# Attention of a small transformer tower as one unrolled stage, with four score banks for the first pass and two for the second

## The diff under test

The three stages become one function with one block, in which every loop is unrolled and all counts are constants. Projections of all batches come first. The loads of the first two units are issued after the 7th and the 9th of the 16 stores of parts. The PSUM banks `at` are four of 512 columns instead of two, the banks `bt` two of 512 instead of two of 1024, so that the second pass has 11 steps a unit instead of 6 when causal, 16 instead of 8 otherwise; the projections use the same banks. The output copy goes from VectorE to ScalarE. The sums of a unit go through DRAM and come back spread over 32 partitions each, VectorE inverts that 128 x 512 tile, GpSimd scales the unit's output with it. The output projection runs one row tile of 128 tokens per unit, 8 units behind; the last 8 row tiles come after the loop. The intermediate copy `XS` of the input is gone.

```diff
-def stage_heads(nc, X, V, split_d, w, bias_cols, v_bias, rope):
+def stage_attention(nc, X, Y, V, ident_d, split_d, share_d, w, bias_cols, v_bias, causal, rope=None, out_bias=None):
+    LAG = 8
+        b_steps = [(kt, range(h, h + 1)) for kt in (0, 1) for h in range(AG)]
+        b_steps += [(2, range(0, 2)), (2, range(2, 4)), (3, range(0, 4))]
+    else:
+        b_steps = [(kt, range(h, h + 1)) for kt in range(TB) for h in range(AG)]
-        at = [s.ps(f"at{i}", [P, T]) for i in range(2)]
-        bt = [s.ps(f"bt{i}", [P, 2 * T]) for i in range(2)]
+        EX = [s.sb(f"EX{kt}", [P, AG, T - q0[kt]]) for kt in range(TB)]
+        at = [s.ps(f"at{i}", [P, T]) for i in range(4)]
+        bt = [s.ps(f"bt{i}", [P, T]) for i in range(2)]
         pv = s.ps("pv", [P, T])
+        my = s.ps("my", [P, 2, D])
+        mt = my[:, 1, :].bitcast(BF16).rearrange("p (j t) -> p j t", t=P)
+        yp = my[:, 0, :]
+        pj = [(at[0], at[1]), (at[2], at[3])]
...
         def units(eng, turn):
-            with eng.Fori(0, B - 1) as b:
+            for b in range(B):
                 for hg in range(NG):
                     turn(b, hg)
-            for hg in range(NG):
-                turn(B - 1, hg)
...
# sync
+                def share(k):
+                    if 0 <= k - 2 < U:
+                        u = k - 2
+                        sp.wait_ge(ao_ready, u + 1)
+                        if u >= 2:
+                            sp.wait_ge(share_spread[u % 2], 16 * (u // 2))
+                        sp.dma_start(share_d[u % 2], AO[AD:P:Q4, u % NG, u // NG * T:(u // NG + 1) * T]) \
+                            .then_inc(share_stored[u % 2], 16)
+                    if 0 <= k - 3 < U:
+                        u = k - 3
+                        sp.wait_ge(share_stored[u % 2], 16 * (u // 2 + 1))
+                        if u >= 2:
+                            sp.wait_ge(ao_scaled, u - 1)
+                        sp.dma_start(RB[u % 2][:], share_d[u % 2].unsqueeze(1).to_broadcast([AG, Q4, T])) \
+                            .then_inc(share_spread[u % 2], 16)
...
+                for k in range(4 * B):
+                    store(k)
+                    if k == 6:
+                        load(0, 0)
+                    if k == 8:
+                        load(0, 1)
                 units(sp, turn)
+                for k in range(U, U + 3):
+                    share(k)
# gpsimd, in each unit
+                def scale(u):
+                    pool.wait_ge(inverted, u + 1)
+                    part = AO[:, u % NG, u // NG * T:(u // NG + 1) * T]
+                    pool.tensor_tensor(part, part, RB[u % 2][:], ALU.mult).then_inc(ao_scaled, 1)
# tensor
-                    bank = at[(NA * hg + i) % 2]
-                        pe.wait_ge(a_max, index - 1)
+                    bank = at[index % 4]
+                    if index >= 4:
+                        pe.wait_ge(a_max, index - 3)
...
+                    out_rows(NG * b + hg - LAG)
+                def out_rows(n):
+                    b = n // TB
+                    if n % TB == 0:
+                        pe.wait_ge(ao_scaled, NG * (b + 1))
+                    pe.wait_ge(mt_ready, min(n + LAG + 2, U))
+                    if n:
+                        pe.wait_ge(y_copied, n)
+                    for g in range(NG):
+                        mm = pe.matmul(yp, AO[:, g, n * P:(n + 1) * P], wo[:, g, :],
+                                       start=(g == 0), stop=(g == NG - 1))
+                    mm.then_inc(y_mm, 1)
...
+                for b in range(B):
+                    project(b)
# scalar, in each unit
+                        if i == 0 and u:
+                            copy_out(u - 1)
+                        if i == 1:
+                            take_out(u - 1 - LAG)
# vector
                     for i in range(NA):
-                        if i == NA - TAIL // 2:
-                            copy_out(b, hg)
+                        if i == NA // 2:
+                            invert(NG * b + hg - 3)
                         if ahead:
                             maxima(*ahead, i)
+                def invert(u):
+                    dve.wait_ge(share_spread[u % 2], 16 * (u // 2 + 1))
+                    dve.reciprocal(RB[u % 2][:], RB[u % 2][:]).then_inc(inverted, 1)
```

More of the change, by code:

```diff
@@ L975, in stage_softmax @@
-def stage_softmax(nc, V, AO, split_d, ident_d, causal):
+    n_load = 2 + turned
+    tiles = [(n, half) for half in range(2) for n in range(2)]
+    LAG = 8
     if causal:
@@ L984, in stage_softmax @@
         a_steps += [(qt, range(h, h + 1)) for qt in (2, 3) for h in range(AG)]
-        b_steps = [(0, range(0, 2)), (0, range(2, 4)), (1, range(0, 2)), (1, range(2, 4)),
-                   (2, range(0, 4)), (3, range(0, 4))]
+        b_steps = [(kt, range(h, h + 1)) for kt in (0, 1) for h in range(AG)]
+        b_steps += [(2, range(0, 2)), (2, range(2, 4)), (3, range(0, 4))]
     else:
         a_steps = [(qt, range(h, h + 1)) for qt in range(TB) for h in range(AG)]
-        b_steps = [(kt, range(h, h + 2)) for kt in range(TB) for h in (0, 2)]
+        b_steps = [(kt, range(h, h + 1)) for kt in range(TB) for h in range(AG)]
     NA, NB = len(a_steps), len(b_steps)
@@ L998, in stage_softmax @@
     with ExitStack() as stack:
-        s = Space(nc, stack, "sm" + str(nc.next_id()))
+        s = Space(nc, stack, "at" + str(nc.next_id()))
+        AO = s.sb("AO", [P, NG, B * T])
+        if V is None:
+            V = s.sb("V", [P, NT, D])
+        wo = w["o"]
+        bc = s.sb("bc", [P, 4])
+        bv = s.sb("bv", [P, D])
+        cs = s.sb("cs", [P, 2, T]) if turned else None
+        RA = [s.sb(f"RA{i}", [P, T]) for i in range(2)] if turned else None
+        RS = [s.sb(f"RS{i}", [P, T]) for i in range(2)] if turned else None
+        F = [s.sb(f"F{i}", [P, T]) for i in range(2)]
+        R = [s.sb(f"R{i}", [P, T]) for i in range(2)]
+        parts = [s.sb(f"parts{i}", [P, NP, T], BF16) for i in range(4)]
         ident = s.sb("ident", [P, P])
@@ L1010, in stage_softmax @@
         MT = [s.sb(f"MT{i}", [AG * NP, T], BF16) for i in range(2)]
-        EX = s.sb("EX", [P, TB, AG, T])
-        at = [s.ps(f"at{i}", [P, T]) for i in range(2)]
-        bt = [s.ps(f"bt{i}", [P, 2 * T]) for i in range(2)]
+        EX = [s.sb(f"EX{kt}", [P, AG, T - q0[kt]]) for kt in range(TB)]
+        at = [s.ps(f"at{i}", [P, T]) for i in range(4)]
+        bt = [s.ps(f"bt{i}", [P, T]) for i in range(2)]
         pv = s.ps("pv", [P, T])
-        mt = s.ps("mt", [P, TB, P], BF16)
-        loaded = s.sem("loaded")
+        my = s.ps("my", [P, 2, D])
+        mt = my[:, 1, :].bitcast(BF16).rearrange("p (j t) -> p j t", t=P)
+        yp = my[:, 0, :]
+        pj = [(at[0], at[1]), (at[2], at[3])]
+        vb = [bt[0][:].rearrange("p (j d) -> p j d", d=D), bt[1][:].rearrange("p (j d) -> p j d", d=D)]
+        RB = F
+        U = B * NG
+        loaded = s.sem("loaded")
+        inverted = s.sem("inverted")
+        share_stored = [s.sem(f"share_stored{i}") for i in range(2)]
+        share_spread = [s.sem(f"share_spread{i}") for i in range(2)]
+        ao_scaled = s.sem("ao_scaled")
+        y_mm = s.sem("y_mm")
+        y_copied = s.sem("y_copied")
+        bo_loaded = s.sem("bo_loaded")
+        w_loaded = s.sem("w_loaded")
+        p_mm = s.sem("p_mm")
+        p_free = s.sem("p_free")
+        rotated = s.sem("rotated")
+        f_ready = s.sem("f_ready")
+        high_ready = s.sem("high_ready")
+        rest_ready = s.sem("rest_ready")
+        mid_ready = s.sem("mid_ready")
+        low_ready = s.sem("low_ready")
+        stored = [s.sem(f"stored{i}") for i in range(4)]
+        v_mm = s.sem("v_mm")
+        v_copied = s.sem("v_copied")
         identb_ready = s.sem("identb_ready")
@@ L1052, in load @@
                 def load(b, hg):
-                    sp.wait_ge(b_mm, NB * (NG * b + hg + 1))
+                    u = NG * b + hg
+                    if u >= 4:
+                        sp.wait_ge(b_mm, NB * (u - 3))
+                    if hg < 2:
+                        for i in range(4):
+                            sp.wait_ge(stored[i], 16 * NP * (b + 1))
                     row = 0
@@ L1058, in load @@
                         heads = slice(hg % 2 * AG, (hg % 2 + 1) * AG)
-                        q, k = (split_d[n][ds(b, 1), hg // 2, :, :, heads, :] for n in range(2))
+                        q, k = (split_d[n][b:b + 1, hg // 2, :, :, heads, :] for n in range(2))
                         sp.dma_start(QS[hg][rows, :, :],
@@ L1075, in turn, with store @@
                     maxima(b, hg)
-                sp.dma_start(ident[:], ident_d).then_inc(loaded, 16)
-                load(0, 0)
-                load(0, 1)
+                    share(NG * b + hg)
+                def share(k):
[13 more added lines that the diff above has]
+                            .then_inc(share_spread[u % 2], 16)
+                def store(k):
+                    b, i = divmod(k, 4)
```

(196 more changed lines are left out.)

109 lines of the change are left out of this document (12 added, 97 removed).

## The computation

```python
q, k, v = heads(x @ Wq + bq), heads(x @ Wk + bk), heads(x @ Wv + bv)   # (B, 16, 512, 16)
# two of the stages: q, k = rope(q), rope(k)
att = einsum('bhqd,bhkd->bhqk', q, k) * 16 ** -0.5
# three of the stages: att = where(causal, att, -inf)
att = softmax(att, axis=-1)
y = merge(einsum('bhqk,bhkd->bhqd', att, v)) @ Wo + bo
```

## Baseline

| | |
|---|---|
| time, median of 3 | 4608.37 us |
| profiled execution: its own time / its span | 4610.56 / 4608.6 us |
| mean granted TensorE clock | 0.874 |
| PE busy | 3623.8 us (79%) |
| DVE busy | 2330.3 us (51%) |
| ACT busy | 1307.3 us (28%) |
| POOL busy | 1253.4 us (27%) |
| DMA, mean | 52 GB/s |

### One profiled run, no edit

The page is one execution under the profiler, slowest core; times in us unless marked ns, Lnnn a source line. Parts: engine busy times, 40 slices in busy tenths (PEclk is TensorE's granted clock), DMA queues, the critical chain, the costliest instruction groups (busy, mean ns, idle before and its releaser), DMA issues. The chain is left out here.

```text
span 4608.6 us, 57967 instructions
## 1 busy us (share of the span) xinstructions
PE 3623.8 (79%) x15458; PEld 2173.9 (47%) x15459; DVE 2330.3 (51%) x6780; ACT 1307.3 (28%) x2624; POOL 1253.4 (27%) x2191
## 2 busy tenths in 40 slices
PE   7788888887679789997697595698579659588767
PEld 5255555555534445554344263222434435356445
DVE  0599999997266311113363223475466311278232
ACT  1333333333225211111352111365225212211222
POOL 0388888887021100000211102100021110266000
PEclk9788888888789889998798697799789879799889
DMA  2333333331122010000220401211032030100000
GB/s 92 101 72 71 68 71 69 74 74 37 32 88 77 6 42 21 20 0 26 83 75 13 175 28 44 82 57 33 24 88 77 4 138 23 37 6 0 20 20 19
DMA packets 116692, 240.59 MB, mean 52 GB/s; under 512 B 18195, under 2 KB 83093, under 8 KB 111893
## 3 DMA queue, kind: packets, MB, share of 16 engines
q1 hardware_dynamic: 95556, 200.71, 16.3%
q10 hardware_dynamic: 17874, 29.40, 1.8%
q0 software_dynamic: 3072, 8.39, 0.5%
HBM read 194.41 MB, written 42.21 MB: 51 GB/s over the span
## 5 line engine op out<-in xcount | busy, mean ns | idle before, releaser
L1278 DVE TENSOR_REDUCE sm_MX<-sm_at 128x1 f32<-128x512 f32 (+3 forms) x784 | 487.8, 654 | 227.1 <-PE sm_at L1157 159.4
L597 PEld LDWEIGHTS cell_so<-cell_SQ,cell_ident 128*128 128x128 f32 x2048 | 427.9, 221 | 135.7 <-issue 110.6
L609 PE MATMUL cell_kb<-KN,cell_sel 128*128 128x512 f32 x512 | 344.3, 761 | 181.8 <-DVE cell_T L640 177.4
L597 PE MATMUL cell_so<-cell_SQ,cell_ident 128*128 128x128 f32 x2048 | 479.3, 396 | 5.5 <-POOL cell_SQ L709 5.5
L687 ACT ACTIVATE cell_S<-cell_T 128x128 f32<-128x128 f32 x1024 | 283.7, 277 | 643.1 <-DVE cell_T L647 638.4
L718 POOL TENSOR_TENSOR cell_BS<-cell_S,BT 128x128 f32<-128x128 f32 x1024 | 415.8, 406 | 176.6 <-ACT cell_S L687 116.3
L1260 ACT ACTIVATE sm_EX<-sm_bt 128x1024 f32<-128x1024 f32 (+2 forms) x416 | 371.3, 921 | 271.0 <-PE sm_bt L1176 198.5
L1606 PE MATMUL ex_first<-XT,ex_w 128*128 x896 | 407.5, 599 | 26.4 <-DMA ex_w<-in_e_w 14.3
L1153 PE MATMUL sm_at<-sm_KS,sm_QS 96*128 96x512 bf16 (+3 forms) x1024 | 304.2, 347 | 124.6 <-DMA sm_KS<-split_k 96.9
L219 POOL TENSOR_TENSOR Y<-H,Y 128x1024 f32<-128x1024 f32 x33 | 87.1, 2666 | 1141.9 <-POOLq L1572 828.8
L647 DVE TENSOR_TENSOR cell_T<-cell_BS,cell_T 128x128 f32<-128x128 f32 x1024 | 297.4, 290 | 24.2 <-POOL cell_BS L718 6.1
(11 more groups left out here) (351 smaller groups left out, 5424.1 us busy)
## 6 DMA issues: line engine op xcount, KB each, us to landing
cell_QB<-queries SPq DMA_DIRECT2D x64, 512.0 KB, 7.7
Y<-queries SPq DMA_DIRECT2D x64, 512.0 KB, 8.5
sp_w<-in_e_w ACTq DMA_DIRECT2D x28, 1024.0 KB, 12.8
split_q<-hd_parts SPq DMA_DIRECT2D x96, 128.0 KB
split_k<-hd_parts SPq DMA_DIRECT2D x96, 128.0 KB
sm_QS<-split_q SPq DMA_DIRECT2D x64, 192.0 KB
sm_KS<-split_k SPq DMA_DIRECT2D x64, 192.0 KB
ex_w<-in_e_w SPq DMA_DIRECT2D x12, 768.0 KB, 6.8
```

The costliest lines, as they stand in the source:

```text
L597: mm = pe.matmul(so3, ident[:], SQ[(i - 1) % 2][:, :, :, j], start=(j == 0), stop=(j == HD - 1))
L609: pe.matmul(kb[g % 4][:], sel[i % 2][:], KN[:, 2 * pp:2 * pp + 2, :], start=True, stop=True).then_inc(kb_ready, 1)
L1278: dve.tensor_reduce(MX[hg % 2][:, qt, heads[0]:heads[-1] + 1], at[(NA * hg + i) % 2][:, 0:len(heads) * n] .rearrange("p (h k) -> p h k", k=n),
```

## On the chip

Run time went down by 3.0%.

The changed kernel took 4469.86 us, median of four runs (4468.22 to 4473.19), against 4609.85 us (4606.01 to 4611.34) before: a ratio of 0.9698, 95% interval 0.9682 to 0.9715, or 140 us less. The profiled execution spans 4469.3 us (4608.6 before) at a mean granted clock of 0.889 (0.874 before).

The account below looks back on a forecast made before the run. The prediction took VectorE to become the limit inside the attention loops, with TensorE mostly waiting around them. From 4608 us it took 224 outside the loops and added 41 inside, giving 4425 us, range 4375 to 4485.

Parts of the forecast that it names:

- Outside the loops: Around the loops of four attention stages: early loads, shorter chain behind and projections save 56 us a stage, 224 for four.
- 32 us a stage expected behind the loop: Behind the loop: only the last units' sums, reciprocals and half the output rows remain, estimated 30 us for 62.
- mostly waits: Around the loop: TensorE mostly idle, 34 us at clock 0.53 between projections and loop, 62 us behind it.
- 20 us a stage for the loads: Before the loop: loading queries and keys during the projections brings the first scores about 20 us earlier.
- 4 for the projections: Projections in each attention stage: they save perhaps 4 us.
- Inside the loops: Attention loops: the causal loop 9 us longer, the non-causal one 14, together 41 us.
- VectorE becomes the limit: Attention loops: VectorE's work sets the period, 10.2 us a causal unit, 14.5 non-causal for 14.
- the tiles' price: Loop: TensorE takes 8 of the 16 output rows into it, 1.77 us each.
- off the path: Loop: halved exponentials cost ScalarE about 1 us a unit, without lengthening the loop.
- the prediction's chief worry: Loop: VectorE's reciprocal at full spread width takes 3.5 us for 512 columns.
- The strongest way to the other side: Loops: TensorE stalls per reciprocal, adding 53 us a stage plus some 5, about 4616 us; chances: slower 0.03, within 0.2% 0.02.

## Afterwards

### Why the prediction was right, and which term of it was not

The kernel became 140 us faster (4609.85 to 4469.86 us), because work that had stood between the stages with TensorE waiting was overlapped (236.2 us less outside the attention loops, 96.9 more inside), and because four score banks kept the new reciprocals from stalling TensorE (126.2 us, by putting the old banks back). 4425 us had been forecast, within 4375 to 4485. The forecast was 12 us too small outside the loops and 56 too small inside; the difference of the two, not a good sum for each, kept the time 15 us inside the range. A loop here runs from the first second-pass matmul to the start of the last exponential.

**Outside the loops, right.** The prediction took 56 us a stage, 224 for four, off the parts around the loop. The parts measured give, over four stages, 68.7 us before the first scores, 15.3 up to the second pass, 139.9 behind the loop and 12.3 elsewhere, 236.2 together. The 32 us a stage expected behind the loop were 35 (241.5 to 101.6 us over four). But much of that only changed its place: with all output rows behind the loop the parts behind it are 63.1 us longer, the loops 53.9 us shorter, and the kernel took 4475.39 us, in an interval that overlaps that of the changed kernel. The rest of the gain there goes with the shorter chain of the sums and with the spreading matmuls that are gone; it was not taken apart. That TensorE "mostly waits" around the loop was read too strongly as well: behind it, it was busy 45.39 of 62 us. The mechanism ahead of it is shown: with the loads of the first units held until all stores had landed, the kernel took 4521.27 us, and the first scores came 51.9 us later over four stages. So the early loads are worth three quarters of the 68.7 us; that the missing barriers, the missing input copy and the unrolling bring the rest was not tried part by part. Forecast were 20 us a stage for the loads and 4 for the projections: it was 20.7 and 20.5 together in the rotary stages and 13.6 and 13.9 in the others, where the loads delay the stores that ScalarE waits for; the early loads alone are 17.7 and 17.3 us in the rotary stages and 8.4 and 8.5 in the others. The 15.3 us up to the second pass belong to the banks: with the old ones that part took 71.1 us, for 72.1 before and 56.8 after.

**Inside the loops, the term that was mis-sized.** The prediction added 9 us for each causal loop and 14 for the other, 41 together; it was 19.0, 19.6, 17.7 and 40.6, or 96.9. The failed step is "VectorE becomes the limit": it took one engine's sum (10.2 us a causal unit on VectorE) as the new period and gave TensorE's added rows no time of their own. Even that sum lay just under the present period of 10.4 us (166 by 16 units), so the 9 us do not follow from it. In the causal loop of the second attention VectorE is busy 132.49 of 184.80 us and TensorE 169.06, and with the reciprocal cut to 16 columns that loop stayed at 184.4 us. What lengthened the loops, in three steps (us; a short reciprocal is one of 16 columns instead of 512):

| step | second attention, causal | third, not causal | all four |
|---|---|---|---|
| from the kernel before to the unrolled stage with its old banks and a short reciprocal | 164.6 to 177.2 | 215.9 to 223.1 | +41.9 |
| from the old banks (two of 512, two of 1024 columns) to four and two of 512 | 177.2 to 184.4 | 223.1 to 239.4 | +33.8 |
| from the short reciprocal to the full one | 184.4 to 184.2 | 239.4 to 256.5 | +21.2 |

The first step holds the output row tiles, of which seven of eight lie in the loop as cut here; taken out of the changed kernel's loops they gave back 12.8 us in the second attention and 17.4 in the third. There the first step cost only 7.2 us in all, so unrolling or VectorE's lighter work must have won something back; that was not separated. The prediction had the tiles' price (1.77 us each; 1.97 us in the trace after) but let them vanish in VectorE's time, though the stretch showed TensorE busy 152.00 of 160 us. The second step comes with the new banks, most likely with the second pass in steps of one bank: ScalarE's exponentials of 512 columns take 0.60 us each where those of 1024 took 1.02, and TensorE's weight loads wait 57.9 us for exponentials in the second attention's loop instead of 25.9. The prediction called the exponentials "off the path"; these waits put them on it in part. The longer sum on ScalarE and the shallower buffer were not separated, but the buffer has a share in it: with three banks for each pass those waits were 34.0 us instead of 58.4. The loops were no shorter all the same (4479.35 us in all): with one score bank fewer the weight loads waited 24.5 us for VectorE's maxima instead of 7.0. The reciprocal, the prediction's chief worry, cost the three causal loops 3.0, nothing and 1.3 us, and the other one 17.1 us.

**The strongest way to the other side was real, under other banks.** The prediction said that TensorE, in order, might stall for each reciprocal and bring the time to 4616 us. With the banks of the kernel before put back in the unrolled stage it took 4596.1 us and the loops were 198.8 us longer than in the kernel before, 50 a stage, where this rival had added 53 and some 5. The second attention's loop took 217.2 us, and TensorE stood up to 3.2 us at a time until VectorE read a bank. The reciprocal costs 172.9 us there and 33.7 us with four score banks. So the four and two banks alone are worth 126 us, nearly all of the measured gain; 101.3 of it lies in the three causal loops, and nothing in the one that is not causal (257.1 us with the old banks, 256.5 with the new). Yet they pay only because of the reciprocal: with a short one they lose 12.9 us, a difference small enough for the intervals of the two kernels to overlap. The Trainium skill, Perfetto Trace Analysis, section Matmuls, asks that independent groups of matmuls rotate through different banks, so that emptying one overlaps the next group. The runs agree and add the condition: two banks were enough for reductions of up to 0.69 us, and not when a 3.34 us instruction stood among them.

### What to carry to other kernels

Size a buffer between two in-order engines by the longest single instruction that its reader runs between two reads, not by the reader's busy share: 3.34 us of reciprocal behind two banks cost 173 us, behind four 34 us. When work moves into a loop where TensorE is 95% busy, add its time to the loop, whatever idle time other engines have: here 11.4 to 12.8 of 13.8 us in the causal loops came back when it was taken out. Time between stages can come back when the loads of the next stage need only the first results of this one (17 us a stage, or 8), but look at what those loads push aside (here ScalarE's wait of 4.96 us for a store).

### What the runs showed of the hardware

Reciprocal on VectorE took 3.34 us for 128 x 512 float32, against 0.68 us for a maximum over as many columns of PSUM, five times as long for each column; the 256 columns of the kernel before took 1.75 us, so in these two sizes it goes with the columns. With the unrolled instruction streams the DMA of instructions rose from 2.08 to 2.62 MB; what that costs was not separated.

Between first scores and second pass the granted clock was 0.81 in the second attention, a mix of the two levels of 2.4 and 1.2 GHz, for 0.50 before, the lower level throughout. The early scores are not the reason: with the loads held back, TensorE had been idle for 19.8 us and the clock was 0.86; with early loads and the old banks it had been idle for 6.8 us and the clock was 0.50. The higher clock came with more than two score banks, in the causal stages alone (with early loads 0.81 to 0.87 with four, 0.50 to 0.55 with two); in the third attention it was 0.50 before and after. In the causal loop with the old banks the stalls for VectorE went with a granted clock of 0.91, for 0.99 with the new ones. Behind the loop, TensorE stood still for 2.23 us and the next row tile then took 3.43 us at a granted clock of 0.56, where the others take 1.97 us.
